# The residual's input fetched by two gathers on GpSimd in place of one plain transfer from SyncE

### Which function is being tuned?

```python
x = x + _L0_attn_ref(_layernorm(x, axis=-1), ...)          # the x that is added here
x = x + _L0_xattn_ref(_layernorm(x, axis=-1), ctx_1024, ctx_1024, ...)
x = x + _L0_ffn_ref(_layernorm(x, axis=-1), ...)
```

### What was edited?

The step `load_residual` moves from SyncE's list to GpSimd's, where it stands directly before the first mask of sequence 0 of its block. The transfer of 256 KB becomes two gathers of 128 rows of 1 KB, one for each sequence, by a table of row numbers that GpSimd fills once at the start. The semaphore counts 32 for each block in place of 16. Both orders lose or gain one letter for each block; the other steps keep their order.

```diff
 DONE_BY = {
-    SYNC: ("load_x", "load_context", "load_residual", "load_weights", ...
+    SYNC: ("load_x", "load_context", "load_weights", ...
-    POOL: ("pad", "rstd", "add_b4", ...
+    POOL: ("pad", "load_residual", "rstd", "add_b4", ...
...
+        token_rows = sb("token_rows", [P, CORE_BATCH], mybir.dt.int32)
...
-        x_again_loaded = signal("x_again_loaded", 1, 16)
+        x_again_loaded = signal("x_again_loaded", NSEQ, 16)
...
-                if kind == "load_residual":
-                    if b >= 1:
-                        for s in range(NSEQ):
-                            sp.wait_ge(residual_added[SELF_OUT][s].sem, residual_added[SELF_OUT][s].at(b - 1))
-                    sp.dma_start(x_again[:, :, :], rows(x, b)).then_inc(x_again_loaded.sem, 16)
...
+            nc.gpsimd.iota(token_rows[:, :], pattern=[[SEQ, CORE_BATCH]], base=0, channel_multiplier=1)
...
+                if kind == "load_residual":
+                    if b >= 1:
+                        for s in range(NSEQ):
+                            pool.wait_ge(residual_added[SELF_OUT][s].sem, residual_added[SELF_OUT][s].at(b - 1))
+                    for s in range(NSEQ):
+                        row = b * NSEQ + s
+                        nc.gpsimd.indirect_dma_start(
+                            x_again[:, s, :], None, x.rearrange("s t d -> (s t) d"),
+                            bass.IndirectOffsetOnAxis(ap=token_rows[:, row:row + 1], axis=0)).then_inc(
+                                x_again_loaded.sem, 16)
```

More of the change, by code:

```diff
@@ L211 @@
 DONE_BY = {
-    SYNC: ("load_x", "load_context", "load_residual", "load_weights", "pack_queries", "pack_keys", "unit", "top_pack",
+    SYNC: ("load_x", "load_context", "load_weights", "pack_queries", "pack_keys", "unit", "top_pack",
            "coef_spread", "store"),
-    POOL: ("pad", "rstd", "add_b4", "context_lo", "mask", "latent_rstd", "rotary_add", "rotary_lo", "scale", "split_lo"),
+    POOL: ("pad", "load_residual", "rstd", "add_b4", "context_lo", "mask", "latent_rstd", "rotary_add", "rotary_lo", "scale", "split_lo"),
     SCALAR: ("weight_hi", "constants", "norm_hi", "rotary_hi", "latent_hi", "values_copy", "context_hi",
@@ L233 @@
     SYNC: (
-        "WIKWWUIWWIWWKKWIIIWWZWIXIUIIKKIXTFSSDIKIKCITSXSIDICFKKFITXSSKDCIIFIFTIXSSKDCFFKTXSISICKDFFSTKXDSCFFK"
-        "XDCFFGFG"),
+        "WIKWWIWWIWWKKWIIIWWZWIXIIIKKIXTFSDIKIKCITXSIDICFKKFITXSKDCIIFIFTIXSKDCFFKTXISICKDFFTKXDSCFFKXDCFFGFG"),
     POOL: (
-        "ZIKZIIIZZZZIIIKIZVUIVZIUVVUUIIIKXIIXIVUUVUVVUIIIIIIXIIIFKFFTITTTFFFIISFSSSFXIFFXFIITXFFFTTTFFFFFKSFS"
-        "SISIIFIFXFFIIFFFXFFFTTFTTFFFFFFSFSISSFIIKIXFIFIFFFFFFTTFFTTFFFFXFFFFSSSFSIIIFIXFFFXFFTFFKFFTTTFFFIFF"
-        "FFFSSSSFFXFXFFFKFFFTTTTFFFFFFFFFFSSSSFFXXFFFFFFFFFFFFFFFFFFFGFFFFGFFFGFGFFGGFGFFGGGGFGGGGFGFGFGG"),
+        "ZIKZIIIZZZZIIIKIZVUUIVZIUVVUUIIIKXIIXIVUUUVUVVUIIIIIIXIIIFKFFTITTTFFFIISSFSSSFXIFFXFIITXFFFTTTFFFFFK"
+        "SSFSSISIIFIFXFFIIFFFXFFFTTFTTFFFFFFSSFSISSFIIKIXFIFIFFFFFFTTFFTTFFFFXFFFFSSSSFSIIIFIXFFFXFFTFFKFFTTT"
+        "FFFIFFFFFSSSSSFFXFXFFFKFFFTTTTFFFFFFFFFFSSSSSFFXXFFFFFFFFFFFFFFFFFFFGFFFFGFFFGFGFFGGFGFFGGGGFGGGGFGF"
+        "GFGG"),
     SCALAR: (
```

### What did one profiled run look like?

How to read it: one execution, slowest core, us unless ns; L and a number is a source line. 1 busy time by engine, 2 the same in 40 slices (tenths; PEclk the granted TensorE clock), 3 DMA queues, 4 the chain that set the end, 5 groups by cost and what they waited for, 6 DMA issues and landing times.

```text
span 470.1 us, 12746 instructions; the slowest of 8 cores (463.6 to 470.1 us)
## 1 busy us (share of the span) xinstructions
PE 415.2 (88%) x4902; PEld 347.1 (74%) x4902; DVE 354.7 (75%) x979; ACT 252.4 (54%) x569; POOL 230.7 (49%) x308
## 2 busy tenths in 40 slices
PE   6669878977999989999999989997899998879995
PEld 6558677755878867887788777885788777657884
DVE  3667899999678899888988898688667676576433
ACT  2535646663587367636854567546564642533432
POOL 3746656322665553656357524752364334412665
PEclk9788989999999999999999999999999999999999
DMA  7656235410521233121313005221510040002201
GB/s 195 168 146 188 69 98 128 139 46 26 178 80 35 64 95 117 32 81 55 114 64 92 26 2 126 63 65 47 148 36 4 25 134 25 3 24 91 90 3 46
DMA packets 43849, 37.20 MB, mean 79 GB/s; under 512 B 5644, under 2 KB 40844, under 8 KB 42764
## 3 DMA queue, kind: packets, MB, share of 16 engines
q1 hardware_dynamic: 43788, 36.38, 27.0%
HBM read 21.38 MB, written 2.16 MB: 50 GB/s over the span
## 4 chain that ended last, share of the span: by engine, by line
PE 39%; DVE 29%; POOL 9%; issue 8%; ACT 7%; DMA 3%; SPq 3%; POOLq 0%; DVEq 0%; ACTq 0%
PE gate_up_bank L1264 11%; PE down_bank L1264 7%; PE score_bank L1441 5%; PE setup_bank L1264 5%; DVE top_score L1163 4%; POOL hidden_c L814 3%; PE out_bank L1470 3%; DVE gated L1230 2%; POOL hidden_lo L819 2%; SPq L657 2%; ACT probs L936 2%; PE out_bank L1264 2%; DMA ctxT_in<-in_ctxT 2%; PE out_bank L1478 2%; DVE hidden L1240 1%
## 5 line engine op out<-in xcount | busy, mean ns | idle before, releaser
L819 POOL TENSOR_TENSOR hidden_lo<-hidden_c,hidden_hi 128x256 f16<-128x256 f32 x70 | 46.9, 671 | 69.7 <-ACT hidden_hi L971 69.6
L1163 DVE TENSOR_REDUCE top_score<-score_bank 128x4 f32<-128x512 f32 x102 | 68.6, 685 | 11.4 <-PE score_bank L1441 10.9
L1264 PE MATMUL gate_up_bank<-xT_hi_ffn,wide_hi 128*128 128x256 f16 x280 | 77.0, 275 | 0.0
L1264 PE MATMUL gate_up_bank<-xT_hi_ffn,wide_lo 128*128 128x256 f16 x280 | 76.8, 274 | 0.0
L1264 PE MATMUL gate_up_bank<-xT_lo_ffn,wide_hi 128*128 128x256 f16 x280 | 76.8, 274 | 0.0
L814 POOL TENSOR_TENSOR hidden_c<-hidden,coef_rows 128x256 f32<-128x256 f32 x56 | 40.7, 726 | 54.9 <-DVE hidden L1240 48.3
L936 ACT ACTIVATE probs<-score_bank 128x512 f32<-128x512 f32 x102 | 59.6, 598 | 14.5 <-PE score_bank L1441 14.0
L971 ACT CAST hidden_hi<-hidden_c 128x256 f16<-128x256 f32 x70 | 28.3, 404 | 55.4 <-POOL hidden_c L814 52.2
L1230 DVE SCALAR_TENSOR_TENSOR gated<-tanh_sb,gate_up_bank 128x256 f32<-128x256 f32 x70 | 29.2, 417 | 29.7 <-ACT tanh_sb L957 29.4
L786 POOL TENSOR_SCALAR_AFFINE_SELECT probs<-probs 128x512 f32<-128x512 f32 x64 | 40.3, 644 | 13.9 <-ACT probs L936 13.7
L957 ACT ACTIVATE tanh_sb<-gate_up_bank 128x256 f32<-128x256 f32 x70 | 26.8, 382 | 21.1 <-PE gate_up_bank L1264 20.2
(11 more groups left out here) (289 smaller groups left out, 1224.3 us busy)
## 6 DMA issues: line engine op xcount, KB each, us to landing
coef_rows<-coef_scratch_ffn SPq DMA_DIRECT2D x7, 1024.0 KB, 5.3
x_in<-in_x SPq DMA_DIRECT2D x8, 256.0 KB, 3.4
ctxT_in<-in_ctxT SPq DMA_DIRECT2D x16, 128.0 KB, 3.3
x_again<-in_x SPq DMA_DIRECT2D x8, 256.0 KB, 3.0
q_packed_selfo<-self_qk_hi SPq DMA_DIRECT2D x64, 32.0 KB
k_packed_selfo<-self_qk_hi SPq DMA_DIRECT2D x32, 64.0 KB, 2.4
k_packed_crosso<-cross_qk_hi SPq DMA_DIRECT2D x32, 64.0 KB, 3.1
q_packed_crosso<-cross_qk_hi SPq DMA_DIRECT2D x32, 64.0 KB, 2.4
```

The lines of the kernel that those rows point to most:

```text
L819: nc.gpsimd.tensor_tensor(f.hidden_lo[:, n % 2, :], f.hidden_c[:, n % 2, :], f.hidden_hi[:, n % 2, :], ALU.subtract).then_inc(f.hidden_lo_ ...
L1163: nc.vector.reduce_max((top_prompt if b in PROMPT[z] else top_score)[s][:, heads:heads + HG], bank[:, :].rearrange("p (h k) -> p h k", h=H ...
L1264: last = mm(dst, a, b, start=(n == 1 and not opened), stop=(closes and n == 3 * len(pairs)), skip_group_check=True)
```

### How long did it take before?

| what | before |
|---|---|
| time, median of 3 runs | 471.63 us (471.51 to 472.83) |
| profiled execution, span of its slowest core | 470.1 us |
| spans of the 8 cores in it | 463.6 to 470.1 us |
| TensorE (PE) busy | 415.2 us, 88% |
| VectorE (DVE) busy | 354.7 us, 75% |
| ScalarE (ACT) busy | 252.4 us, 54% |
| GpSimd (POOL) busy | 230.7 us, 49%, 308 instructions |
| chain that ended last, by engine | PE 39%, DVE 29%, POOL 9%, issue 8%, ACT 7%, DMA 3%, SPq 3% |
| transfers of x_again | 8, of 256 KB each |

### What did the forecast say?

The matrix engine, busy 88% in fixed order, slows only where another engine makes it wait. GpSimd's gathers add 0.8 us per block, 6.4 us over eight, less a few tenths for SyncE: likeliest 478 us, range 472 to 487.

### What happened to the run time?

Slower: a run takes 3.1% more time than it did.

| what | before | after |
|---|---|---|
| time, median | 472.23 us (4 runs) | 487.1 us (486.17 to 487.39, 4 runs) |
| ratio, with its 95% interval | 1 | 1.0306 (1.0279 to 1.0334) |
| profiled execution, slowest core | 470.1 us | 485.7 us |
| TensorE busy | 415.2 us | 419.2 us |
| GpSimd busy, instructions | 230.7 us, 308 | 247.3 us, 325 |

What follows compares the result with a forecast made beforehand.

Steps and rivals of the forecast that it cites:

- the slack: GpSimd idles between masks in other blocks, swallowing half or more of the delay; 0.8 us per block counted, 6.4 us for eight.
- SyncE's relief: SyncE's queue loses eight issues of 0.47 us, 3.7 us, but is not the bottleneck; a gain of a few tenths.
- The price of a gather: Preparing one 128-row gather on GpSimd: 1.2 us, between 0.47 and somewhat over 1.27; 2.4 us per block, 19 us in all.
- in the fifth block nearly all of a pair's 2.4 us comes through: Fourth-to-fifth block: GpSimd runs back to back, so mask, subtraction and reciprocal root all move by about 2.4 us.
- the residual add doesn't wait: At each block's residual add: no wait for the gathered data, as values, turn and projection lie between masks and add.
- The way to the other side: Gathers cost about 0.47 us, hidden in GpSimd's idle time; a freed queue helps query packing: about 470 us; faster 0.07.

### Why was the prediction wrong?

It forecast slower, 478 us, by GpSimd's time for the gathers in line with other work; the time is 487.1, at the outer edge of its range and a tenth of a microsecond beyond. The main cause is the one that it named, more than twice as large: GpSimd, which does its work in a fixed order, spends 2.5 us in each block on preparing two gathers, directly ahead of masks and differences that TensorE waits for. The step that failed is the slack: idle time was to swallow all but 0.8 us of a block's delay on average, and 1.9 us came through. With the residual's input loaded by SyncE again and the sixteen gathers writing a tile that nobody reads, the kernel still took 486.0 us, 1.027 times the time before, where the change has 1.031.

- That SyncE's relief is worth little: right, as far as can be seen. No block became shorter by it, though no run measures it alone.
- The price of a gather, estimated at 1.2 us: right, with some luck, as it was chosen between 0.47 us and somewhat over 1.27 us and no line of a trace priced it. The trace shows 1.0 us busy and 0.24 us idle ahead of it.
- That in the fifth block nearly all of a pair's 2.4 us comes through: right. All that follows moved by about 2.5 us on the slowest core, and by 3.1 us on the mean of the cores.
- That in the other blocks idle time swallows half or more, 0.8 us on the average block and 6.4 us in all: wrong, and the main error. With 2.4 us of that for the fifth block, less than 0.6 us were left for each of the other seven, and no line of a trace had shown it. By the two traces the blocks added 0.4, 3.0, 2.5, 0.0, 3.1, 0.6, 4.4 and 1.2 us, 1.9 on average. The first, fourth and sixth swallowed nearly all of their pair and the eighth half, but the second, third and seventh, like the fifth, passed on all of it or more: the one block that the prediction had looked at closely was no exception. It also took slack as a share of the delay. With one gather for each block in place of two the kernel took 476.5 us, 1.010 times the time before: the first 1.24 us of each block cost 4.0 us in sum by the traces, the second 10.3.
- In the second block, 3.0 us, part of the delay came by a way that the prediction doesn't name: masks that piled up behind the gathers held up an operation of VectorE, and on the same four of the eight cores TensorE then waited 2.2 to 3.2 us for VectorE (0.5 us before).
- That the residual add doesn't wait, since the values, the turn and the projection lie between the masks and it: wrong. This holds for sequence 0, whose masks follow the gathers. The add of sequence 1 reads the same tile, waits for both gathers, and comes first in every block, and from the third block on the gathers stand behind its masks, not ahead of the block's first one as the prediction has it. In the third, seventh and eighth block the data came too late for it: in the trace of the slowest core VectorE sat idle 2.5, 5.3 and 0.7 us ahead of it, and on every core it waited in these three. In the seventh block this cost about 2 us more than the gathers' time alone (4.4 against 2.2 us with the gathers unread); in the whole time the two differ by 1.1 us (487.1 and 486.0), less than the scatter of the runs lets one tell apart.
- Left out of the sum: what a pause costs behind it. After TensorE's 4.85 us of standing in the seventh block the granted clock of a stretch of 10 us was 0.70, partly at 1.2 GHz, where all of it had been at 2.4 GHz before, and the products with the values took 1.94 us in place of 1.08. What this costs in the whole time no run shows; the mean granted clock of the eight cores fell from 0.984 to 0.974, and with the gathers unread, where this pause is gone, it was 0.971.
- The way to the other side, a gain by idle time and a freer queue: did not come. With the gathers moved into GpSimd's idle stretches the kernel took 476.4 us, ratio 1.011: most of the loss goes, and no gain appears.

### What carries over to other kernels?

An engine at 49% is not free: a new step there costs what its place costs, and the same pair of gathers cost 4.4 us in one place and 0.4 us in another. Before a step moves to another engine, look in every block at what stands right behind its new place, and who waits for that; slack swallows the first part of a delay, not a share of it. A transfer moved to another queue also gets a new earliest time: ask for every reader, above all the one that runs ahead, whether it is due sooner.

### What did the runs show of the hardware that had not been expected?

The instruction of a transfer issued by GpSimd ends well before its data is there: the second gather of the seventh block ended at 332.21 us, the last packet of the pair at 333.66, and the add that waited for it began at 334.07. The Trainium skill's page Perfetto Trace Analysis, in the section DMA Instruction — SWDGE (GPSIMD), says that the profile's end of such an instruction is the writing of its last descriptor and not the movement of the data; the trace agrees, with 1.86 us from the instruction's end to the add and 1.45 us to the last packet.

Masks that pile up behind the gathers also hold up VectorE. In the second block the difference of a weight chunk, whose two inputs and output lie in the on-chip buffer, took 3.75 us where it took 1.23 before (timelines of GpSimd and of VectorE after, then of VectorE before, all core 4):

```profile
74.34 4.55 POOL L793 TENSOR_SCALAR_AFFINE_SELECT probs<-probs 128x512 f32<-128x512 f32 x6
```

```profile
74.64 3.75 DVE L985 SCALAR_TENSOR_TENSOR down_lo<-coef_rows,down_hi 128x1024 f16<-128x1024 f32 x1
```

```profile
72.44 1.23 DVE L978 SCALAR_TENSOR_TENSOR down_lo<-coef_rows,down_hi 128x1024 f16<-128x1024 f32 x1
```

It took 3.0 to 3.8 us on four of the eight cores, and 1.2 to 1.5 us on the others. With the gathers unread in the same places it again took 3.0 to 3.8 us on four cores; with the gathers moved away, or one plain transfer in their place, it took 1.23 us on all eight. TensorE paid for it, since the maximum that it waits for stands behind this difference (waits of TensorE after, core 4):

```profile
PE gate_up_bank L1454 <- DVE top_prompt L1170: 3.5, 2, 3.0
```

The Trainium skill's page SBUF — State Buffer, in the section SBUF: two separate sides, says that VectorE instructions with two inputs there and GpSimd's instructions that read there exclude each other on one pair of ports: the one that starts first has the pair for its whole instruction, and the other is held up entirely. The trace agrees in so far as one is held up, but for longer than one of GpSimd's masks (0.63 us): by its end, 78.39 us, and its usual 1.23 us, an estimate, VectorE's operation came to its turn at 77.2 us, behind five masks that followed each other without a gap.
